# A graph network's attention stage: the edge one-hots built by VectorE comparisons instead of ScalarE distance and ramp

**Trace summary.** The page is one execution under the profiler, slowest core; times in us unless marked ns, Lnnn a source line. Parts: engine busy times, 40 slices in busy tenths (PEclk is TensorE's granted clock), DMA queues, the critical chain, the costliest instruction groups (busy, mean ns, idle before and its releaser), DMA issues. The chain is left out here.

```text
span 3076.1 us, 38719 instructions
## 1 busy us (share of the span) xinstructions
PE 1942.4 (63%) x9938; PEld 1594.3 (52%) x9938; DVE 1585.3 (52%) x4435; ACT 1175.4 (38%) x3344; POOL 1688.0 (55%) x1704
## 2 busy tenths in 40 slices
PE   5436787878775878787884244555556654554367
PEld 2225676766663666676663234554445433333267
DVE  4245777676752233423233344566678664454256
ACT  2245556565422223233331234454545322222144
POOL 3366666566203555565651666666656666766700
PEclk9655555556567899899997566667678777767679
DMA  5644444344103223232322444444433332332264
GB/s 212 242 137 129 129 118 132 106 134 122 53 9 88 63 70 80 65 81 66 84 62 77 144 133 136 142 142 140 145 111 102 92 100 89 98 96 88 79 241 143
DMA packets 232129, 344.52 MB, mean 112 GB/s; under 512 B 100354, under 2 KB 149283, under 8 KB 230565
## 3 DMA queue, kind: packets, MB, share of 16 engines
q0 software_dynamic: 66560, 163.90, 18.7%
q1 hardware_dynamic: 165317, 177.80, 18.5%
HBM read 279.74 MB, written 63.38 MB: 112 GB/s over the span
## 5 line engine op out<-in xcount | busy, mean ns | idle before, releaser
L1446 POOL DMA_INDIRECT e_gathered<-msg_src_table,src_idx x416 | 396.3, 953 | 420.6 <-issue 266.7
L727 POOL DMA_INDIRECT e_gathered<-rel_src_table,rel_idx x416 | 433.6, 1042 | 303.0 <-issue 247.0
L1999 POOL DMA_INDIRECT e_kv<-kv_table,src_idx x416 | 411.7, 990 | 259.7 <-issue 185.8
L2013 POOL DMA_INDIRECT rows_by_src<-e_kv,e_row x416 | 420.8, 1012 | 214.0 <-issue 188.4
L2106 PE MATMUL e_ps_q<-e_window,e_spread 128*128 128x128 f32 x1664 | 285.4, 330 | 184.5 <-ACT e_spread L2247 91.5
L2106 PEld LDWEIGHTS e_ps_q<-e_window,e_spread 128*128 128x128 f32 x1664 | 268.2, 242 | 224.4 <-issue 202.3
L2245 ACT ACTIVATE e_spread<-e_offsets,e_minus_lane 128x512 f32<-128x512 f32 x208 | 149.0, 716 | 566.1 <-remote 344.4
L788 PE MATMUL e_ps_r<-e_window,e_spread 64*128 64x128 f32 x832 | 204.4, 418 | 153.4 <-DMA e_window<-rel_dst_table 125.8
L788 PEld LDWEIGHTS e_ps_r<-e_window,e_spread 64*128 64x128 f32 x832 | 175.1, 308 | 180.9 <-DMA e_window<-rel_dst_table 135.0
L2142 PE MATMUL e_ps_a<-e_onehot,e_weighted 128*128 128x128 f32 (+1 forms) x832 | 147.2, 336 | 180.2 <-DVE e_weighted L2393 83.9
L1709 DVE TENSOR_TENSOR e_shifted<-e_ps_m,e_b 128x512 f32<-128x512 f32 x104 | 71.8, 691 | 351.8 <-PE e_ps_m L1544 216.9
(11 more groups left out here) (488 smaller groups left out, 4240.4 us busy)
## 6 DMA issues: line engine op xcount, KB each, us to landing
e_offsets<-quad_offsets SPq DMA_DIRECT2D x104, 512.0 KB
n_rows<-rows_by_src SPq DMA_DIRECT2D x26, 1032.0 KB
e_keys<-tile_keys SPq DMA_DIRECT2D x104, 128.0 KB
e_window<-rel_dst_table SPq DMA_DIRECT2D x416, 32.0 KB
e_mixed<-in_edge_attr_dram SPq DMA_DIRECT2D x103, 128.0 KB
rel_src_table<-t_up SPq DMA_DIRECT2D x5, 2560.0 KB
e_gathered<-rel_src_table,rel_idx POOLq DMA_INDIRECT x416
e_gathered<-msg_src_table,src_idx POOLq DMA_INDIRECT x416
```

The lines of the kernel that those rows point to most:

```text
L727: pool.indirect_dma_start(gathered[:, q % GS, j, :], None, rel_table, bass.IndirectOffsetOnAxis(ap=rel_idx[:, q * J + j:q * J + j + 1], ax ...
L1446: pool.indirect_dma_start(gathered[:, q % GS, j, :], None, msg_table, bass.IndirectOffsetOnAxis(ap=src_idx[:, q * J + j:q * J + j + 1], ax ...
L1999: pool.indirect_dma_start(kv[:, q % RING, j, :], None, kv_table, bass.IndirectOffsetOnAxis(ap=src_idx[:, q * J + j:q * J + j + 1], axis=0) ...
L2013: pool.indirect_dma_start(in_order, bass.IndirectOffsetOnAxis(ap=row[:, q // 2 % RS, q % 2 * J + j:q % 2 * J + j + 1], axis=0), kv[:, slot ...
```

**Timings so far.**

| engine | busy us, whole span | busy us, 1690 to 2960 us | instructions, whole span |
|---|---|---|---|
| TensorE matmul | 1942.4 | 642.42 | 9938 |
| VectorE | 1585.3 | 702.84 | 4435 |
| ScalarE | 1175.4 | 458.11 | 3344 |
| GpSimd | 1688.0 | 822.07 | 1704 |

**Reference program.**

```python
a = jnp.einsum('eho,eho->eh', kw, q[dst]) * rel_pri * inv_sqrt_d     # kw: a row per edge, by src
ae = jnp.exp(a - segment_max(a, dst)[dst])
attn = ae / segment_sum(ae, dst)[dst]
h_agg = segment_sum(m * attn[..., None], dst)                        # m: a row per edge, by src
...
gathered = vals[:, None] * x[cols]                                   # fourth layer; here cols = dst
side = segment_sum(gathered, rows)                                   # here rows = src
```

**Modification.** For the case of one window per group (nw == 1, the one that runs here), both one-hots are made by VectorE with one equality comparison each, straight from the offsets and the node marks. ScalarE's seven instructions a group are no longer issued in that case. The comparisons stand in VectorE's turn after the weighting and the score or row of the turn before, and ahead of the addition into nodes. They make the one-hots for turn t + 1, as ScalarE did.

```diff
 def act_program(act, nw, gw, early):
-                if nw == 1:
-                    spread_out(False, 0)
                 for t, ps, g, part in turns(early):
...
-                    for which in expansions(t + 1 if nw == 1 else t, early):
-                        spread_out(*which)
-                    if nw == 1:
-                        if t + 1 in totals:
-                            mark(totals[t + 1])
-                    else:
+                    if nw > 1:
+                        for which in expansions(t, early):
+                            spread_out(*which)
                         for p in ps:
                             mark(p)
...
 def dve_program(dve, nw, gw, early):
+                def spread_out(rows, q):
+                    n = number[rows, q]
+                    slot = (rows * Q + q) // 2
+                    dve.wait_ge(offsets_in[slot % OS], 16 * (slot // OS + 1))
+                    hold(dve, expanded, n - 1)
+                    dve.tensor_scalar(spread[:, n % 2, :], offsets[:, slot % OS, q % 2, :], lane[:, 0:1], None, ALU.is_equal).then_inc(spread_made, 1)
+
+                def mark_nodes(p):
+                    hold(dve, summed, p - 1)
+                    dve.tensor_tensor(onehot[:, p % 2, :, :], marks[:, :].unsqueeze(1).to_broadcast([P, J, REACH + 2]),
+                                      part_t[:, p * J:(p + 1) * J].unsqueeze(2).to_broadcast([P, J, REACH + 2]), ALU.is_equal).then_inc(marked, 1)
...
+                if nw == 1:
+                    spread_out(False, 0)
                 for t, ps, g, part in turns(early):
                     for p in ps:
                         weigh(p)
                     for rows, q in expansions(t - 1 if nw == 1 else t, early):
                         (weigh_row if rows else score)(q)
+                    if nw == 1:
+                        for which in expansions(t + 1, early):
+                            spread_out(*which)
+                        if t + 1 in totals:
+                            mark_nodes(totals[t + 1])
                     for p in waiting if nw == 1 else ps:
                         add(p)
```

**Outcome.** The edit hardly moved the run time (+0.24%).

| | median | lowest to highest | runs |
|---|---|---|---|
| before | 3083.28 us | 3068.64 to 3097.21 | 42 |
| after | 3088.52 us | 3077.11 to 3108.41 | 42 |

The ratio is 1.0024 with a 95% interval of 1.0013 to 1.0035: the kernel became slower by 0.0024 x 3083 = 7.4 us (4.0 to 10.8 us); the medians differ by 5.2 us, which lies in that interval.

A forecast was written before the change was run, and what follows sets the result against it. The prediction took GpSimd to pace the stage, except the turn-over from gathers to scatters, which runs at VectorE's speed. It summed 3079 us + 5 us paid there - 1 us given back = 3083 us, range 3065 to 3098 us.

The forecast's parts named there:

- GpSimd sets the pace of the stage, and VectorE's added work is free there: Stage outside the turn-over: GpSimd bounds turns of about 5.8 us, so most of VectorE's added 131 us costs nothing.
- The turn-over runs at VectorE's own speed: Where gathers turn into scatters (2290 to 2390 us), GpSimd is about six turns ahead and must wait for VectorE.
- Six turns at 0.82 us each, about 5 us: In the turn-over, each of six turns pays 0.82 us for VectorE's added comparisons, about 5 us in all.
- The shorter way from offsets to one-hot gives back 1 us: In the turn-over, the path from offsets to one-hot is roughly 0.9 us shorter, giving back about 1 us.
- The rival: Turn-over and GpSimd's longer pauses hang on the ScalarE, TensorE, VectorE chain: about 3061 us; faster by over 0.2% given 0.25.

**Why the prediction was right in kind and short in size.**

Forecast were 3083 us, 4 us over the 3078.91 us known then, with a chance of 0.43 for "within 0.2%" and 0.32 for "slower by over 0.2%". Measured were 3088.52 us against 3083.28 us for the kernel before, in 42 runs of each, and a ratio of 1.0024 (1.0013 to 1.0035), so 7.4 us more. The ratio lies just past 0.2% and its interval has 0.2% inside it, so the runs don't settle which of the two outcomes came true. Of the 5.5 us between 3083 and 3088.52 us, 4.4 us are the kernel before itself, which was at 3078.91 us in three runs and at 3083.28 us in 42. The range of 3065 to 3098 us would have held a kernel of unchanged speed as well; what the forecast had right beyond it is the sign and the place of the loss.

**The main cause.** The kernel is slower because GpSimd, which sets the pace, stands idle for 30.0 us instead of 22.6 us between its last gather and its first scatter, and waits there for turns in which VectorE now has a pair of comparisons more, 0.74 us a turn. VectorE is busy for 20.05 us of that stretch before and 27.08 us after. With ScalarE making the one-hots again in turns 85 to 105 of the 208 alone, the idle time was 21.5 us and the ratio to the kernel before 0.9994 (0.9977 to 1.0012), though 268 of the 312 comparisons stayed on VectorE. With VectorE making them in those 21 turns alone the idle time was 30.0 us, and with VectorE doing the same work into a tile that nothing reads, and ScalarE unchanged, 29.9 us. How the 7.4 us divide between the comparisons and what follows from them is shown in one trace only: about 4.5 us of comparisons (an estimate from their starts), 2.5 us of other VectorE work because it is one group further behind, 2.2 us of new waits for TensorE, less a pause of 1.9 us that only the trace before has there. TensorE's granted clock in the stretch was 0.82 after and 0.98 before; no run separates its share.

**"GpSimd sets the pace of the stage, and VectorE's added work is free there": right for this change, wrong as a rule.** The gathers took 613.2 us before and 613.0 us after, the scatters 611.3 and 609.0 us, though VectorE had about 120 us more to do in the stage. But three more comparisons per turn in the scatter part raised VectorE from about 56% to 83% busy, the scatters took 625.4 us instead of 609.0 us, and the ratio was 1.0057. The forecast had read a constant 67 to 71 transfers per 100 us as proof that the pace is GpSimd's alone, and did not see that single transfers and short waits can grow before the count shows it.

**"The turn-over runs at VectorE's own speed": right in the main.** The turn-over is the part where gathers turn into scatters. GpSimd's count of 51 in 100 us and VectorE's 82% had pointed at it, and four extra comparisons in each of five turns there confirmed it: 9.8 us more VectorE work in the idle stretch, 12.0 us more idle time. VectorE is busy for nine tenths of the stretch, not all of it.

**"Six turns at 0.82 us each, about 5 us": about right, and not the whole loss.** The price of a turn came from a 443 ns operation and a scaled 557 ns one. The comparisons themselves took 477 and 426 ns in the median, 0.90 us together, but back to back their records overlap and a pair takes 0.74 us. Five to six turns lie in the idle stretch, with twelve comparisons and about 4.5 us. What the sum left out is that VectorE, slower in the turns before, is already further behind when GpSimd stops gathering: 99 scores of 104 done instead of 100. Over how many turns that builds up is open. With turns 97 to 102 alone put back the idle time was 26.7 us, but that execution also had a pause of 7.3 us on VectorE.

**"The shorter way from offsets to one-hot gives back 1 us": it did not, and a wait came in its place.** The two ScalarE steps take 716 + 630 ns and the comparison 477 ns, but in the kernel before VectorE never waited for TensorE in the idle stretch, so there was no latency to save. In the changed kernel it waited 2.2 us there, ahead of its comparisons, for TensorE to release the "spread" buffer. The sum gave 4 us and 7.4 us were measured: what it lacked is the 1 us that was not given back, the lag that had built up before, and these waits.

**The rival** (the turn-over hangs on the chain from ScalarE over TensorE to VectorE, so the time falls to 3061 us) is out: with the chain made shorter the time rose, and with VectorE's turn made longer and the chain untouched the idle time was 29.9 us.

**What to carry to other kernels.**

Here, taking 412 us of work off ScalarE, for which the pace-setting engine did not wait, gained nothing. What counted was how full the receiving engine is in the worst stretch, not on average: VectorE had 45% of the stage free, but only 11% of the stretch where the work was paid for. Look for the one long idle time of the engine that sets the pace, find who is busy throughout it, and keep new work out of its turns there and of the turns that lead up to it. When a move is wanted for other reasons, make it turn by turn: here the 185 other "spread" comparisons could stay on VectorE with no loss that was measured. And before a half-way value in one trace is read as a half-way cause, look in that trace for a pause that the others don't have.

**What the runs showed of the hardware.**

**Indirect transfers issued by GpSimd last longer beside some VectorE instructions.** Between 2330 and 2930 us of the kernel before, the 148 scatters with no VectorE instruction beside them took 0.97 us each. The 42 whose longest neighbour was the running count (tensor_tensor_scan, 128x392) took 0.97 + 9.0/42 = 1.18 us. With VectorE doing the change's comparisons into a tile that nothing reads it was 0.97 + 19.0/45 = 1.39 us, and with three more comparisons in each turn from 125 on 0.97 + 18.9/43 = 1.41 us; this overlap alone is 10.0 us and 11.5 us more than in the kernels that they were built from (9.0 and 7.4 us). But the run with turns 85 to 105 alone on VectorE, whose scatters run beside the same VectorE program as before, had 0.97 + 15.5/46 = 1.31 us, 6.5 us more than the kernel before. So where the scans fall against the scatters lengthens these by several us, and it varies between executions without more load. From the timeline of the kernel with the comparisons into that tile, a scatter under a scan and one without:

```profile
2499.97 1.65 POOL L2014 DMA_INDIRECT rows_by_src<-e_kv,e_row  x1 [0.31 <-DVE e_kv L2323]
2500.21 0.56 DVE L2330 TENSOR_TENSOR e_inside<-iota,tile_part_t 128x392 f32<-128x392 f32 x1
2500.81 0.97 DVE L2334 TENSOR_TENSOR_SCAN e_tally<-e_renew,e_inside 128x392 f32<-128x392 f32 x1
...
2504.50 0.98 POOL L2014 DMA_INDIRECT rows_by_src<-e_kv,e_row  x1 [0.30 <-issue]
```

The Trainium skill, in "GPSIMD Engine Reference", section 1, Specifications, says that GpSimd shares its SBUF interfaces with VectorE and that instructions in a two-port mode or with two SBUF inputs contend. The trace agrees for the scan, which has two SBUF inputs. For the new comparison of 512 columns, which has one tensor input, it shows little: scatters whose longest neighbour it was took 0.97 + 1.4/40 = 1.00 us in the changed kernel. The trace doesn't say in which mode it ran. No run took the scans away, so this is a reading of traces and not an isolated cause.

**A 512-wide float32 comparison from SBUF to SBUF** took 465 ns at least and 477 ns in the median on VectorE, and the next instruction started 0.39 us after its start (median, where nothing held it up); ScalarE's distance and ramp for the same tile took 716 + 630 ns.
